# Three query tiles of 384, 512 and 512, gathers and six blends inside the last one, and an earlier plan

## The edit

It changes things.

More of the change, by code:

```diff
@@ L46 @@
 WINDOW = OWN + 2 * HALO
-WINDOW_TILES = -(-WINDOW // TILE_ROWS)
-WINDOW_LAST = (WINDOW - (WINDOW_TILES - 1) * TILE_ROWS) * N // P
+WINDOW_SUBS = (3, 4, 4)
+WINDOW_TILES = len(WINDOW_SUBS)
+WINDOW_FROM = tuple(sum(WINDOW_SUBS[:t]) for t in range(WINDOW_TILES + 1))
+assert WINDOW_FROM[-1] * P == WINDOW * N
 assert WINDOW * N % P == 0
 EARLY_TILES = WINDOW_TILES - 1
-EARLY_ROWS = EARLY_TILES * TILE_ROWS - 1
+EARLY_ROWS = WINDOW_FROM[EARLY_TILES] * P // N - 1
 def first_row(core):
@@ L1662, in window_attention @@
     LAST = COUNT - 1
-    subs = [SUB] * LAST + [WINDOW_LAST]
+    subs, base = WINDOW_SUBS, WINDOW_FROM
+    odd_base = [sum(len(range(1, n, 2)) for n in subs[:t]) for t in range(COUNT + 1)]
     scale = float(CR) ** -0.5
@@ L1667, in window_attention @@
     CHUNKS = MC
-    SPAN_AT, SPAN = 7, 16
+    SPAN_AT, SPAN = (3, 7), (22, 16)
     CHANNEL_AT, TURN_AT, MIX_AT = 23, MT - 4, 2
[L1670 to L1673, removed]
+    MATRICES_AT, MATRIX_AT = 24, 27
+    ROWS_AT = {(1, 29): (0,), (1, 30): (1,), (2, 4): (2,), (2, 5): (3, 4), (2, 20): (5,)}
+    ROWS_EARLY = 6
+    CONV_AT, CONV_COPY_AT, ADD_AT, MASK_AT = 6, 8, 8, 11
+    PLAN_AT = {9: 0, 10: 1, 11: 2, 13: 3, 14: 4}
+    FIRST_AT = {19 + 3 * (n // 2) + n % 2: n for n in range(TAPS_WITHIN)}
+    BLEND_AT = {21 + 3 * g + c: (2 * g, c + 1) for g in range(TAPS_WITHIN // 2) for c in range(3)}
     FIRST_UNITS = subs[0] * MC
@@ L1682, in window_attention @@
                 total = subs[t + 1] * MC
-                found += [("max", t + 1, n) for n in range(total) if SPAN_AT + n * SPAN // total == k]
+                found += [("max", t + 1, n) for n in range(total) if SPAN_AT[t] + n * SPAN[t] // total == k]
                 found += [("turn", t + 1, h) for h in range(2)] if k == TURN_AT else []
@@ L1686, in window_attention, with unit_bank, first_units @@
                 found += [("channel", t, k - CHANNEL_AT)]
-            found += [("matrix", t, 0)] if t == 0 and k == MATRIX_AT else []
-            found += [("rows", t, ROWS_AT[t, k])] if (t, k) in ROWS_AT else []
+            found += [("matrix", t, 0)] if t == 1 and k == MATRIX_AT else []
+            found += [("rows", t, i) for i in ROWS_AT.get((t, k), ())]
             units_at[t, k] = found
             unit_order += found
-    last_rows = [("rows", LAST, i) for i in range(len(ROWS_AT), TWOS)]
+    last_rows = [("rows", LAST, i) for i in range(ROWS_EARLY, TWOS)]
     unit_order += last_rows
     number = {u: n for n, u in enumerate(unit_order)}
+    def unit_bank(what):
+        return 6 if what[1] == LAST and what[0] in ("rows", "channel") else 6 + number[what] % 2
+    def first_units(c, half):
+        return range(c * subs[0] + 2 * half, min(c * subs[0] + 2 * half + 2, (c + 1) * subs[0]))
     def chunk_of(t, n):
@@ L1700, in sub_of, with place_of @@
         return n % subs[t] if t == 0 else n // MC
+    def place_of(i):
+        t = max(t for t in range(COUNT) if base[t] <= i)
+        return t, i - base[t]
     with ExitStack() as ctx:
@@ L1727, in window_attention @@
             cqk = before("cqk", [P, TILES, 2 * CR])
-        pix = sb("pix", [P, 2 * TAPS, 4 * C])
         blend, bT, y_own = sb("blend", [P, BLENDS, C]), sb("bT", [P, 2, KC, P]), sb("y_own", [P, 2, C])
-        ATTENDED = HW + COUNT * QT + MT * (C + 2) + MT * C
-        sb("behind", [P, ATTENDED - (2 * TAPS * 4 + BLENDS + 2 + 2) * C])
+        over_Q = sb("over_Q", [P, 2, 4 * C])
+        sb("behind_Q", [P, HW + COUNT * QT - (BLENDS + 2 + 2 + 2 * 4) * C])
+        over_V_hi = sb("over_V_hi", [P, MT // 4, 4 * C])
+        sb("behind_V_hi", [P, 2 * MT])
+        over_V_lo = sb("over_V_lo", [P, MT // 4, 4 * C])
+        pix = [(over_V_hi, over_V_lo)[n % 2][:, n // 2] for n in range(MT // 2)] + [over_Q[:, n] for n in range(2)]
         first_taps = [sb(f"first_tap{n}", [P, 4 * C])[:] for n in range(5)] + [x_in[:, 1].rearrange("p j c -> p (j c)")]
@@ L1778, in _ @@
                 for t in range(COUNT):
-                    wait(sp, y_done, t * SUB)
+                    wait(sp, y_done, base[t])
                     if t < LAST:
@@ L1843, in unit @@
                     at = number[what]
-                    bank = 6 + at % 2
-                    wait(pe, unit_free, at - 1)
+                    bank = unit_bank(what)
+                    wait(pe, unit_free, at if t == LAST and kind in ("rows", "channel") else at - 1)
                     if kind == "max":
-                        c, q0 = chunk_of(t, n), t * QT + sub_of(t, n) * P
+                        c, q0 = chunk_of(t, n), (base[t] + sub_of(t, n)) * P
                         m = nc.tensor.matmul(psum[:, bank, :], Q[0:3 * D, q0:q0 + P], K[0:3 * D, c * BANK:(c + 1) * BANK],
@@ L1853, in unit @@
                             pe.wait_ge(chained, (t + 1) * 4)
-                        for j in (0, 1):
+                        for j in range(min(2, subs[t] - 2 * n)):
                             m = nc.tensor.transpose(psum[0:2, bank, j * P:(j + 1) * P],
@@ L1895, in _ @@
                             pe.wait_ge(q_ready, 2)
-                        for n in range(c * SUB + 2 * half, c * SUB + 2 * half + 2):
+                        for n in first_units(c, half):
                             unit(("max", 0, n))
@@ L1899, in _ @@
                 pe.wait_ge(k_ready, PROJ_PAIRS)
-                for n in range(FIRST_UNITS - SUB, FIRST_UNITS):
+                for n in range(FIRST_UNITS - subs[0], FIRST_UNITS):
                     unit(("max", 0, n))
@@ L2010, in _ @@
                             offsets.mask_power(act, 0)
+                        if t == LAST and k in FIRST_AT:
+                            sampled.first(act, FIRST_AT[k])
                         act.wait_ge(scored, n + 1)
@@ L2152, in _ @@
                             unit(what)
-                        if t == 0 and k == MT // 2:
+                        if t == 1 and k == MATRICES_AT:
                             dve.wait_ge(preload.loaded, 16 * (len(preload.plain) + 1))
@@ L2160, in _ @@
                             offsets.plan(dve, 0, PLAN_AT[k])
+                        if t == LAST and k in BLEND_AT:
+                            first, corner = BLEND_AT[k]
+                            sampled.corners(dve, range(first, first + 2), corner)
                 finish(LAST)
@@ L2518, in keep_outside, with __init__ @@
         dve.drain()
-class Stage:
-    def __init__(self, sync, gather, tensor, scalar, vector):
-        self.sync, self.gather, self.tensor, self.scalar, self.vector = sync, gather, tensor, scalar, vector
+class Sampled:
+    def __init__(self, **steps):
+        (self.sync, self.gather, self.corners, self.vector, self.first, self.turned_copy, self.scalar, self.turns, self.tensor) = (
+            steps[k] for k in ("sync", "gather", "corners", "vector", "first", "turned_copy", "scalar", "turns", "tensor"))
 def deformable(nc, chip, name, first_taps, pix, blend, bT, y, constants, place, weight, offsets, tables, out):
@@ L2578, in gather, with corners @@
             place[:, s, t:t + 1], 0)).then_inc(landing(n)[0], 16)
+    def corners(dve, taps, k):
+        if k == 1:
+            for n in taps:
+                dve.wait_ge(*landing(n))
+            dve.wait_ge(first_corner, taps[-1] + 1)
+        else:
+            dve.drain()
+        for n in taps:
+            slot = blend[:, n % R, :]
+            m = nc.vector.scalar_tensor_tensor(
+                out=slot, in0=taps_at(n)[:, k * C:(k + 1) * C], scalar=weight[:, n // TAPS, n % TAPS, k:k + 1],
+                in1=slot, op0=ALU.mult, op1=ALU.add)
+            if k == 3:
+                m.then_inc(blended, 1)
     def vector(dve):
-        for t0 in range(0, ALL_TAPS, TOGETHER):
-            taps = range(t0, t0 + TOGETHER)
+        for t0 in range(WITHIN, ALL_TAPS, TOGETHER):
             if offsets and t0 == PLAN_AFTER:
@@ L2586, in vector, with first, turned_copy @@
                 offsets.far_total(dve)
-            for n in taps:
-                dve.wait_ge(*landing(n))
-            dve.wait_ge(first_corner, t0 + TOGETHER)
             for k in range(1, 4):
[L2591 to L2599, removed]
+                corners(dve, range(t0, t0 + TOGETHER), k)
         if offsets:
             offsets.keep_outside(dve)
-    def scalar(act):
[L2604 to L2608, removed]
+    def first(act, n):
+        act.wait_ge(*landing(n))
+        wait(act, turned, n - R + 1)
+        nc.scalar.activation(blend[:, n % R, :], taps_at(n)[:, 0:C], ACT.Copy,
+                             scale=weight[:, n // TAPS, n % TAPS, 0:1]).then_inc(first_corner, 1)
+    def turned_copy(act, n):
+        act.wait_ge(turned, n + 1)
+        wait(act, multiplied, n - 1)
+        nc.scalar.activation(bT[:, n % 2], psum[:, TURN_BANK + n % 2, 0:C].rearrange("p (k n) -> p k n", k=KC),
+                             ACT.Copy).then_inc(bT_copied, 1)
+    def scalar(act):
         def finish(s):
@@ L2614, in finish @@
```

(29 more changed lines are left out.)

70 lines of the change are left out of this document (40 added, 30 removed).

## The computation

```python
def _L2_conv_ref(x, Wq, bq, ...):                       # layer 2, N = 4096 pixels, C = 256, Cr = 16
    pos_scores = jnp.einsum('bnc,bmc->bnm', q, k) / scale
    pos_attn = jax.nn.softmax(pos_scores, axis=-1)
    pos_out = jnp.einsum('bnm,bmc->bnc', pos_attn, v).reshape(B, H, W, C)
    ...
    return x + pos_out + chan_out

def _L3_conv_ref(x, offset_w, dcn_w, ...):              # layer 3, K = 9 taps
    off = _conv3x3_same(x, offset_w)                    # 27 channels: dy, dx, mask
    ...
    val = gather(y0i, x0i) * (wy0 * wx0)[..., None] + gather(y0i, x1i) * (wy0 * wx1)[..., None] + gather(y1i, x0i) * (wy1 * wx0)[..., None] + gather(y1i, x1i) * (wy1 * wx1)[..., None]
    sampled = val * mask[..., None]
    out = jnp.einsum('bhwkc,kcf->bhwf', sampled, dcn_w.reshape(K, C, F))
    ...
    return jax.nn.relu(out)
```

## The kernel as it stood

| what | us |
|---|---|
| time, median of 3 | 1733.15 (1732.22 to 1936.02) |
| the profiled execution: its time | 1732.56 |
| its span on the slowest core (core 4) | 1730.7 (cores 1720.2 to 1730.7) |
| TensorE busy | 1593.2 (92%) |
| VectorE busy | 1218.9 (70%) |
| ScalarE busy | 915.9 (53%) |
| GpSimd busy | 705.3 (41%) |

### One profiled run, no edit

The page is one execution under the profiler, slowest core; times in us unless marked ns, Lnnn a source line. Parts: engine busy times, 40 slices in busy tenths (PEclk is TensorE's granted clock), DMA queues, the critical chain, the costliest instruction groups (busy, mean ns, idle before and its releaser), DMA issues. The chain is left out here.

```text
span 1730.7 us, 42801 instructions; the slowest of 8 cores (1720.2 to 1730.7 us)
## 1 busy us (share of the span) xinstructions
PE 1593.2 (92%) x17538; PEld 1396.8 (81%) x17538; DVE 1218.9 (70%) x1844; ACT 915.9 (53%) x2119; POOL 705.3 (41%) x307
## 2 busy tenths in 40 slices
PE   7997699999999999965999999999998999999776
PEld 6883488888888888952999999999997878987555
DVE  3337798888888888816777866876845767746875
ACT  4665254555455545535565565556565644544443
POOL 1002798888888988805031011101101313003552
PEclk9998899999999999985999999999998989999999
DMA  3226311111111111004720010000001220335995
GB/s 86 69 66 194 98 39 39 40 40 49 42 34 44 47 45 34 20 24 146 221 78 8 20 27 27 1 27 27 1 31 43 64 73 1 104 76 155 315 302 186
DMA packets 97830, 127.44 MB, mean 74 GB/s; under 512 B 19209, under 2 KB 79899, under 8 KB 97627
## 3 DMA queue, kind: packets, MB, share of 16 engines
q1 hardware_dynamic: 86171, 82.67, 16.3%
q0 software_dynamic: 11456, 41.95, 7.3%
HBM read 80.67 MB, written 43.91 MB: 72 GB/s over the span
## 5 line engine op out<-in xcount | busy, mean ns | idle before, releaser
L822 POOL TENSOR_TENSOR W_pool<-V,v 128x2048 f32<-128x2048 f32 x96 | 489.8, 5157 | 89.7 <-PE psum L555 59.6
L798 DVE TENSOR_TENSOR W<-V,psum 128x2048 f32<-128x2048 f32 x160 | 401.1, 2563 | 6.6 <-ACT v L678 6.3
L1080 PE MATMUL psum<-attention_V_hi,attention_e_hi 128*128 128x258 f32 x1024 | 293.2, 286 | 5.0 <-DVE layer_y L1217 4.0
L1084 PE MATMUL psum<-attention_V_hi,attention_e_lo 128*128 128x258 f32 x1024 | 289.5, 283 | 0.0
L1082 PE MATMUL psum<-attention_V_lo,attention_e_hi 128*128 128x256 f32 x1024 | 287.9, 281 | 0.0
L1260 DVE TENSOR_TENSOR attention_e_lo<-attention_e,attention_e_hi 128x512 fp32r<-128x512 f32 x256 | 186.3, 731 | 105.9 <-ACT attention_e_hi L1150 105.4
L1149 ACT ACTIVATE attention_e<-psum 128x512 f32<-128x512 f32 x256 | 153.0, 598 | 187.7 <-PE psum L1033 187.4
L1080 PEld LDWEIGHTS psum<-attention_V_hi,attention_e_hi 128*128 128x128 f32 x1024 | 194.0, 189 | 16.6 <-issue 6.9
L1082 PEld LDWEIGHTS psum<-attention_V_lo,attention_e_hi 128*128 128x128 f32 x1024 | 194.5, 190 | 9.8
L1084 PEld LDWEIGHTS psum<-attention_V_hi,attention_e_lo 128*128 128x128 f32 x1024 | 193.9, 189 | 0.0
L555 PE MATMUL psum<-W,att 128*32 128x256 f32 x2560 | 179.6, 401 | 5.7 <-DVE W L798 5.7
(11 more groups left out here) (279 smaller groups left out, 3244.4 us busy)
## 6 DMA issues: line engine op xcount, KB each, us to landing
corners_dram<-attention_zeros SPq DMA_DIRECT2D x20, 512.0 KB, 9.4
e_dram<-S SPq DMA_DIRECT2D x16, 512.0 KB, 5.9
att<-e_dram SPq DMA_DIRECT2D x64, 128.0 KB, 2.7
x_in<-in_x_dram SPq DMA_DIRECT2D x32, 128.0 KB, 2.0
x_in<-in_x_dram SPq DMA_DIRECT2D x64, 64.0 KB, 2.3
x_row<-in_x_dram SPq DMA_DIRECT2D x32, 128.0 KB, 2.1
x_dram<-xn SPq DMA_DIRECT2D x32, 128.0 KB, 2.1
h_dram<-h_out SPq DMA_DIRECT2D x32, 128.0 KB, 2.0
```

The lines of the kernel that those rows point to most:

```text
L798: nc.vector.tensor_tensor(W[:, w % WS], V2[:, c * LC:(c + 1) * LC, :], psum[:, V1[s % 2], None, a * C:(a + 1) * C].broadcast_to([P, LC, C] ...
L822: nc.gpsimd.tensor_tensor(W_pool[:, w % WP], V2[:, c * LC:(c + 1) * LC, :], v1[:, s % 2, a, None, :].broadcast_to([P, LC, C]), ALU.mult).t ...
L1080: nc.tensor.matmul(psum[:, j, 0:C + 2], e_hi[:, k % RING, part], V_hi[:, k, :], start=first, stop=False)
L1084: m = nc.tensor.matmul(psum[:, j, 0:C + 2], e_lo[:, k % RING, part], V_hi[:, k, :], start=False, stop=final)
```

## On the chip

Change in run time: -1.2%.

The changed kernel took 1710.98 us, median of 4 runs (1707.78 to 1718.71), beside 1733.93 us before. The ratio is 0.9877 with a 95% interval of 0.9831 to 0.9924. A second comparison on another chip gave 0.9876 (0.9859 to 0.9894), so the kernel is 1.2% faster, some 21 us. Some executions of every kernel run longer because one die is disturbed (one of the four of the kernel before took 1936.02 us); they are left out of all ratios, though not out of the medians.

A forecast was written before the change was run, and what follows sets the result against it. The prediction took the gathers of the sampling stage to bound the kernel's end. It summed 17 us saved by gathers issued earlier and 5 us given back to -12 us, forecasting 1720 us, range 1706 to 1734.

The forecast's parts named there:

- The transfers limit the sampling stage: Last tile and the sampling behind it: gathers are the limit, 66 taking 1.75 us each, the last landing at 1704.69 us.
- Ten gathers more by the end of attention, worth 17 us: Last attention tile: plan ready about 10 us sooner, about 16 gathers issued instead of 6, 10 x 1.75 = 17 us saved.
- 3 us of stall, as VectorE cannot do e_lo and two corner sums in a step: Last tile: VectorE's blends on top of e_lo make 2.1 us in nine steps of about 1.6, some 3 us of stall.
- 1.75 us given back by the larger last store: Last corner store: four blocks instead of three, as many bytes more as one gather, costing 1.75 us.
- The rival, VectorE standing at a late landing inside the tile and holding TensorE, 2 us in each of nine steps: Last tile: VectorE waiting for a landing holds e_lo and TensorE, costing 18 us, giving 1738 us; no chance of its own.
- VectorE with its 97 us no limit behind attention: Sampling behind attention: VectorE blends 66 taps in 89 us, some 97 with the second plan, ending near 1696 us.

## Looking back

### Why the prediction was right, and where its sizes were off

The prediction was 1720 us within 1706 to 1734 and no difference beyond 2%; measured were 1710.98 us and 1.2% less. The main cause of the gain is that gathers are issued inside the last attention tile: 18 to 20 of the 72 by its end instead of 6. With all beyond six held back, and everything else as changed, the kernel took 1734.28 us, 0.9989 (0.9976 to 1.0001) of the time of the kernel before beside it, and the whole gain was gone.

**The transfers limit the sampling stage: right, though the pace was misread.** The forecast divided the time from the first gather into the ring to a landing at 1704.69 us by all 66, which gives 1.75 us each. That landing ends the row that starts at 1698.25 us, and six gathers were issued from there on, the last one on the same core (core 4) being

```profile
1706.80 1.04 POOL L2577 DMA_INDIRECT window_pix<-corners_dram,place  x1 [0.30 <-DVE window_blend L2593]
```

From issue to issue the pace is 117.5 us for 65, 1.81 us each. That the transfers are the limit is borne out: on core 0 in the second profile of the changed kernel the DMA share stays at 0.92 to 0.96 and 298 to 311 GB/s from 1600 to 1680 us. With one of three corner sums left out, VectorE's busy time from 1590 to 1680 us fell from 78.36 to 56.35 us and the last gather came at the same 99.8 us behind attention. The Trainium skill, "DMA: Bandwidth & Descriptors", section "Measured (HBM→SBUF, 128 partitions, SWDGE, issued from GpSimd)", gives 341 GB/s for a load of 1 MB on a core whose neighbour is idle, and about 358 GB/s for each of two cores that stream at once. The 298 to 311 GB/s of these gathers of half that size, over stretches of 20 us, lie below both; single stretches of 5 us with corner stores among them reach 372, which is above the second figure.

**Ten gathers more by the end of attention, worth 17 us: too few.** This is the term that was mis-sized. The forecast had the plan ready 10 us sooner and 16 gathers issued. The first gather came 33.5 us ahead of the last attention matmul instead of 19.5, 14 us sooner, and 18 to 20 were issued. With the tiles in the old order and everything else as changed it came 28.5 us ahead, so some 9 of the 14 us come from the earlier plan and some 5 from the order of the tiles. With at most sixteen let through, the last gather came 4.7 us later, and the ratio was 0.9891 instead of 0.9876. Each gather is worth about 1.58 us rather than 1.75: between six and nineteen the last one moved from 120.4 to 99.8 us behind attention. So the term is 13 x 1.58 = 20.6 us instead of 17. Why a gather issued ahead saves less than the pace of 1.81 us was not found out.

**3 us of stall, as VectorE cannot do e_lo and two corner sums in a step: wrong.** The forecast added 0.73, two sums of 0.5 and a wait of 0.40 to 2.1 us against a step of 1.6 (in nine steps that would be 4.5 us, not 3). The trace shows e_lo and two sums in 1.57 us: the sums follow each other at 0.40 us, and between the end of e_lo and the first sum lie 0.09 us, not 0.40. Steps with blends took the same 1.66 to 1.68 us as those without, and the last tile took 70.9 us with the blends in it and with the blends put behind it. Attention as a whole was not 3 us longer but 2.2 to 2.4 us shorter (192.7 to 190.3 and 190.5 us), which is less than the cores of one run differ by. What shortened it was not separated: with tiles of 4, 4 and 3 it took 193.0 us again, but there ScalarE waited 3.2 to 4.9 us for gathers inside the last tile.

**1.75 us given back by the larger last store: right in sign, not settled in size.** With the gathers held, all between the end of attention and the last gather took 120.4 us instead of 117.1 with the same six gathers ahead. These 3.3 us hold the fourth block of the store, a third pair of rows turned before the second convolution, and whatever else moved; they were not taken apart.

Put together: -20.6 + 3.3 - 2.2 = -19.5 us beside the 21 us of the ratio. The forecast of -17 + 5 = -12 us missed 3.6 us in the first term and 5.2 us in the stall, and erred the other way by 1.5 us in what is given back. Together these misses are 7.5 us, most of the 9 us between 1720 and 1710.98 us.

**The rival, VectorE standing at a late landing inside the tile and holding TensorE, 2 us in each of nine steps: it happened small, and on ScalarE.** The first six gathers were issued from 1548.6 to 1558.1 us, and VectorE's blends of them show no wait for a landing. ScalarE, which scales the first corner of each tap in the same steps, does: 0.6 to 2.4 us a core in all, nowhere near 18. That it can cost time is seen with the tiles in the old order, where the first gather had 5 us less ahead of it: one such wait of 3.11 us left TensorE idle for 2.44 us.

**VectorE with its 97 us no limit behind attention: right, but close.** With the six blends put back behind attention, the last gather came 6.8 us later and the ratio was 0.9917. All 24 places, the ring's 18 and the six of their own, were full, and GpSimd stood 10.58 us at one blend. With one sum fewer nothing was gained. So with six blends in the tile the transfers stay the limit; whether fewer would do was not tried.

### What to carry to other kernels

A stage that its transfers limit is shortened by starting them under the stage before, in memory that this stage has used up, and each transfer issued there is worth nearly the pace of the stage (1.58 us here, beside 1.81 us from issue to issue) as long as a place is free when it could start. An engine that is 96% busy, and on which the issuing engine waits 19 us, may still not be the limit: taking 28% of its work away moved nothing, but adding six taps to it cost 6.8 us. Look for landings on every engine that an early step makes wait: here the blends fitted beside attention, and it was ScalarE's scaling ahead of them that could hold it. Ask of a wait on the issuing side whether the DMA engines ran dry in it.

### What the hardware showed unexpectedly

In the first profile cores 6 and 7 had their last gather 106 to 107 us behind attention, the other six 95 to 99 us. The delay begins inside attention, on ScalarE, and goes on behind it. Two waits of ScalarE on core 7, and the second of them as it is on core 0:

```profile
1561.98 0.60 ACT L2039 ACTIVATE window_e<-psum 128x512 f32<-128x512 f32 x1 [4.30 <-remote]
1603.93 0.60 ACT L2437 ACTIVATE window_oT<-psum 128x512 f32<-128x512 f32 x1 [16.66 <-DMA x_row<-in_x_dram]
```

```profile
1594.33 0.60 ACT L2437 ACTIVATE window_oT<-psum 128x512 f32<-128x512 f32 x1 [7.85 <-PE psum L2429]
```

"remote" is the profile's word where it finds no instruction of this core that released the wait. Waits put down to it add up to 20.4 us on core 7 and 17.6 us on core 6; the other six cores have none. L2437 copies the result of the second convolution and by the program waits for nothing later than that. On core 0 it starts when the convolution ends; on core 7 the convolution ends at 1599.62 us and the copy starts 4.3 us later, behind the landing of a transfer for which the program has no wait there. What kept these two cores is not shown.

TensorE's clock falls on core 7 too, but later. Busy time by stretch:

```profile
core 7: us, PE busy (x) PEld busy (x) DVE busy (x) ACT busy (x) POOL busy (x), PEclk, DMA share, GB/s
1585.00:1590.00 5.00, 2.29 (x16) 1.94 (x16) 0.78 (x2) 2.27 (x6) 2.67 (x3) 1.00 0.81 215
1590.00:1595.00 5.00, 3.58 (x16) 2.24 (x20) 2.13 (x5) 0.00 (x0) 0.00 (x0) 0.50 0.99 372
1595.00:1600.00 5.00, 5.00 (x34) 1.54 (x27) 4.84 (x12) 0.00 (x0) 2.34 (x3) 0.82 0.79 221
1600.00:1605.00 5.00, 1.54 (x8) 1.06 (x7) 1.45 (x4) 0.87 (x2) 1.52 (x2) 0.87 0.95 312
1605.00:1610.00 5.00, 5.00 (x16) 4.17 (x17) 2.84 (x14) 0.62 (x2) 1.87 (x2) 0.50 0.70 221
1610.00:1615.00 5.00, 5.00 (x29) 4.37 (x28) 4.21 (x20) 3.20 (x9) 0.00 (x0) 0.95 0.35 129
1615.00:1620.00 5.00, 5.00 (x29) 4.32 (x28) 4.82 (x12) 3.63 (x11) 2.32 (x3) 1.00 0.20 45
```

TensorE stood idle for 2.54 us behind a VectorE copy that had itself waited 3.27 us for "remote", and after 2.29 busy us of 5 it was granted 0.50 of its clock (1.2 GHz). It then turned the last rows and ran the second convolution in 6.13 us instead of core 0's 4.49. ScalarE waits in its order for that convolution, so no further tap is scaled, soon none can be blended, and no place of the full ring comes free: the DMA share falls to 0.35 and 0.20. On core 0, where TensorE was busy for 3.35 of the same 5 us, the clock stayed at 1.00 and the share at 0.90 or more. The Trainium skill, "TensorE: Matmul & The Clock Gate", section "What's actually happening" of Part 1, says that "the default state is throttled, and activity releases the throttle"; the rows agree.

The low clock adds to the delay but is not its start, and by itself it cost the gathers nothing: core 4 of the same profile was granted 0.73 from 1595 to 1600 us, its convolution took 5.36 us, and its last gather came at 97.3 us. In the second profile of the same kernel no core showed the delay (97.6 to 100.6 us). The delay of single cores is a likely reason why the four first times lie as far apart as 1707.78 and 1718.71 us; that was only read from the traces and not tried.
